# Attention passes over the edges: from two steps in one slot to three overlapping steps, on one core

**Profile.** One profiled execution on the slowest core, in us unless ns is written; L12 is line 12 of the kernel. 1 busy time (PEld: TensorE's weight loads), 2 busy tenths in 40 slices (PEclk: granted clock), 3 DMA queues, 4 the chain that ended last, 5 costly groups with the idle time before them and its releaser, 6 DMA issues. The chain is left out here.

```text
span 6496.2 us, 75470 instructions
## 1 busy us (share of the span) xinstructions
PE 4626.9 (71%) x19533; PEld 3217.3 (50%) x19533; DVE 3573.5 (55%) x11156; ACT 1709.5 (26%) x5806; POOL 2952.5 (45%) x3095
## 2 busy tenths in 40 slices
PE   2978878885493996775692778639567774877568
PEld 1645656664472443444351555437445553555355
DVE  8867757665144225555006777711157775777732
ACT  1921111110231110001111444313234443444312
POOL 3777747774203007771103766220357651766200
PEclk9989989995796997775896777659767776677659
DMA  2024444441562333331322444226434441434200
GB/s 84 19 81 119 118 99 118 118 118 30 169 207 70 147 142 113 105 105 29 105 68 68 128 116 118 46 76 201 136 117 124 116 100 59 127 110 113 44 9 20
DMA packets 302018, 649.05 MB, mean 100 GB/s; under 512 B 63289, under 2 KB 176314, under 8 KB 297978
## 3 DMA queue, kind: packets, MB, share of 16 engines
q0 software_dynamic: 144448, 384.05, 22.3%
q1 hardware_dynamic: 157242, 261.20, 11.7%
HBM read 512.22 MB, written 132.80 MB: 99 GB/s over the span
## 5 line engine op out<-in xcount | busy, mean ns | idle before, releaser
L1896 POOL DMA_INDIRECT gat_edges_got<-wide_table,gat_edges_index x1248 | 1208.9, 969 | 778.7 <-DVE gat_edges_index L1914 404.3
L2107 PE MATMUL gat_edges_agg<-gat_edges_got,gat_edges_hot 128*128 128x260 f32 x2496 | 1020.2, 555 | 350.4 <-DVE gat_edges_got L1978 251.7
L797 POOL DMA_INDIRECT sage_edges_got<-rows_table,sage_edges_index x832 | 790.0, 949 | 323.8 <-issue 251.0
L2107 PEld LDWEIGHTS gat_edges_agg<-gat_edges_got,gat_edges_hot 128*128 128x128 f32 x2496 | 608.5, 269 | 632.6 <-DVE gat_edges_got L1978 278.0
L2061 ACT ACTIVATE gat_edges_got<-gat_edges_got 128x64 f32<-128x64 f32 x3120 | 753.3, 334 | 0.1
L852 PE MATMUL sage_edges_agg<-sage_edges_got,sage_edges_hot 128*128 128x260 f32 x1664 | 536.5, 435 | 159.0 <-DVE sage_edges_hot L813 87.9
L797 POOL DMA_INDIRECT rel_edges_got<-related_table,rel_edges_index x416 | 393.9, 947 | 524.7 <-SPq L74 398.3
L1988 DVE TENSOR_TENSOR AGG<-AGG,gat_edges_agg 128x260 f32 x1248 | 529.3, 424 | 50.1 <-PE gat_edges_agg L2107 27.9
L852 PE MATMUL rel_edges_agg<-rel_edges_got,rel_edges_hot 128*128 128x256 f32 x832 | 342.0, 523 | 142.7 <-DVE rel_edges_hot L811 68.7
L852 PEld LDWEIGHTS sage_edges_agg<-sage_edges_got,sage_edges_hot 128*128 128x128 f32 x1664 | 292.2, 206 | 281.7 <-DVE sage_edges_hot L813 180.0
L839 DVE TENSOR_TENSOR AGG<-AGG,sage_edges_agg 128x260 f32 x832 | 349.4, 420 | 143.1 <-PE sage_edges_agg L852 137.9
(11 more groups left out here) (477 smaller groups left out, 7574.2 us busy)
## 6 DMA issues: line engine op xcount, KB each, us to landing
related_table<-rel_outs SPq DMA_DIRECT2D x25, 2048.0 KB, 6.3
gat_edges_cold<-cold_hot SPq DMA_DIRECT2D x78, 512.0 KB, 3.9
ffn_experts_w1s<-in_L_ffn_W_dram SPq DMA_DIRECT2D x64, 512.0 KB, 4.6
ffn_experts_w2s<-in_L_ffn_W_dram SPq DMA_DIRECT2D x64, 512.0 KB, 5.8
gat_edges_got<-wide_table,gat_edges_index POOLq DMA_INDIRECT x1248
ffn_experts_rows<-taken_rows SPq DMA_DIRECT2D x64, 256.0 KB, 2.7
made_rows<-ffn_experts_outs POOLq DMA_DIRECT2D x64, 256.0 KB, 5.3
sage_edges_got<-rows_table,sage_edges_index POOLq DMA_INDIRECT x832, 2.8
```

The source lines that it names most:

```text
L797: gp.indirect_dma_start(out=got[:, r, 0:D], out_offset=None, in_=table, in_offset=bass.IndirectOffsetOnAxis(ap=index[:, r:r + 1], axis=0)) ...
L1896: gp.indirect_dma_start(out=got[:, k, :], out_offset=None, in_=table, in_offset=bass.IndirectOffsetOnAxis(ap=index[:, k:k + 1], axis=0)).t ...
L2107: nc.tensor.matmul(agg[:, c % BANKS, 0:TW], hot[:, c % RING, :], rows_of(b, k), start=True, stop=True).then_inc(summed, 1)
```

**Timings so far.**

| what | us |
|---|---|
| median of 3 runs | 6506.86 (6504.13 to 6515.39) |
| the profiled execution | 6497.76 |
| its span | 6496.2 |
| busy PE / DVE / POOL / ACT | 4626.9 / 3573.5 / 2952.5 / 1709.5 |
| first attention stage over the edges, 3547 to 4180 | 633 |
| second, 4763 to 5402 | 639 |
| third, 5480 to 6129 | 649 |

**Task.**

```python
def _gat_layer(h, W, al, ar, b, src, dst, n_nodes, n_heads, d, residual):
    feat = (h @ W).reshape(n_nodes, n_heads, d)          # 4 heads of 64
    el = jnp.einsum('nhd,hd->nh', feat, al)
    er = jnp.einsum('nhd,hd->nh', feat, ar)
    e = el[src] + er[dst]
    e = jnp.where(e > 0, e, NEG_SLOPE * e)               # slope 0.2
    emax = jax.ops.segment_max(e, dst, num_segments=n_nodes)
    ex = jnp.exp(e - emax[dst])
    denom = jax.ops.segment_sum(ex, dst, num_segments=n_nodes)
    alpha = ex / jnp.where(denom[dst] > 0, denom[dst], 1.0)
    msg = alpha[:, :, None] * feat[src]
    rst = jax.ops.segment_sum(msg, dst, num_segments=n_nodes)
    if residual:
        rst = rst + h.reshape(n_nodes, n_heads, d)
    ...
```

**Patch.** The pass over a block becomes three steps in three loops. In loop b the totals of block b, the maxima to the scores of block b+1 and the turning and first half of the maxima of block b+2 are interleaved chunk by chunk. DVE's functions `largest`, `fall` and `weigh` are cut into single operations that stand between adds, each with its wait for the forerunner (`me.wait()`) in front instead of behind. DVE scales three chunks instead of six, ACT thirteen instead of ten. PSUM has four banks for totals instead of three. The three bf16 parts are summed by PE in PSUM (48 products of 8 columns instead of 16 of 24), and DVE's reduction is gone. The hot ring holds three blocks instead of two and lies in XN. As XN's rows are lost by that, the input of `gat2` is stored to a DRAM tensor `aside` in its terms stage (`also`, which was there and unused) and is loaded back by SP at the start of its output stage, in front of the bias.

```diff
@@ -1815,17 +1815,17 @@
-    RQ, BANKS = 4, 3
-    RING = 2 * CB
+    RQ, BANKS = 4, 4
+    RING = 3 * CB
...
-    BY_DVE = (0, 3, 6, 9, 12, 15)
+    BY_DVE = (4, 8, 12)
...
+    QUARTER = CB // 4
...
-        hot = st.sb("hot", [P, RING, P])
+        hot = m.XN[:, :, :].rearrange("p t d -> p (t d)")[:, 0:RING * P].rearrange("p (r n) -> p r n", n=P)
@@ -1882,6 +1881,9 @@
+        def found_of(b):
+            return found[:, b % 2, 0:CB * 2 * HEADS].rearrange("p (k j) -> p k j", j=2 * HEADS)
@@ -1926,68 +1929,106 @@
+            def local_largest(b):
+                me.wait()
+                v.wait_ge(maxima_in, b + 1)
+                me.count(v.tensor_tensor(by_chunk(seen, b % 2), maxima_of(b).rearrange("p (k h) -> p k h", h=HEADS),
+                                         m.absent[:, b * CB:(b + 1) * CB].unsqueeze(2).broadcast_to([P, CB, HEADS]), ALU.add))
+
+            def grow(b):
...
             def weigh(b):
-
+                v.wait_ge(found_in, b + 1)
+                me.count(v.tensor_tensor(score[:, b % 2, :, :], terms(b), found_of(b)[:, :, 0:HEADS], ALU.add))
...
-                me.step(v.tensor_reduce(both[:, :, :], found[:, u, 0:CB * PARTS * 2 * HEADS].rearrange("p (k s j) -> p k j s", s=PARTS, j=2 * HEADS),
-                                        AX, ALU.add))
...
@@ -2003,43 +2044,65 @@
+            for b in range(-2, NBT):
+                old, mid, new = b >= 0, 0 <= b + 1 < NBT, b + 2 < NBT
...
+                for k in range(CB):
+                    if old:
+                        if k in (0, 4, 8):
+                            scale(b, k + 4)
+                        add(b, k, windows)
+                    if mid:
+                        if k == 4:
+                            local_largest(b + 1)
+                        if k == 5:
+                            spread_back(b + 1)
+                        if k == 6:
+                            leak(b + 1)
+                        if k == 7:
+                            first_rest(b + 1)
+                        if k == 8:
+                            third_part(b + 1)
+                        if k == 9 and b >= 0:
+                            carried_leak(b + 1)
+                        if k == 10 and b >= 0:
+                            fall_at_most(b + 1)
+                        if k == 12:
+                            weigh(b + 1)
+                        if k == 13:
+                            below(b + 1)
+                    if new and k == 14:
+                        top(b + 2)
+                    if old:
+                        make_hot(b * CB + k + RING)
+                    if mid:
+                        if k == 4:
+                            grow(b + 1)
+                        if k == 5:
+                            with_there(b + 1)
...
+                    if new and k == 10:
+                        rising(b + 2)
+                if old and b + RQ < NBT:
+                    indices(b + RQ)
@@ -2077,26 +2139,26 @@
             def find(b):
...
                 for k in range(CB):
-                    ins = nc.tensor.matmul(found[:, b % 2, k * wide:(k + 1) * wide], cold[:, b % 2, k, :],
-                                           parts[:, b % 2, k, :, :].rearrange("p s j -> p (s j)"), start=True, stop=True)
+                    for s in range(PARTS):
+                        ins = nc.tensor.matmul(found_of(b)[:, k, :], cold[:, b % 2, k, :], parts[:, b % 2, k, s, :],
+                                               start=(s == 0), stop=(s == PARTS - 1))
@@ -2111,28 +2173,29 @@
+            pe.wait_ge(there_in, 4)
+            for b in range(-2, NBT):
+                old, mid, new = b >= 0, 0 <= b + 1 < NBT, b + 2 < NBT
+                for k in range(CB):
+                    if old:
+                        total(b, k)
+                    if mid and k == 0:
+                        local_maxima(b + 1, 2)
+                    if mid and k == 1:
+                        local_maxima(b + 1, 3)
+                    if new and k == 9:
+                        turn_terms(b + 2)
+                    if mid and k == 11:
+                        find(b + 1)
+                    if new and k == 12:
+                        turn_back(b + 2)
+                    if new and k == 15:
+                        local_maxima(b + 2, 0)
+                        local_maxima(b + 2, 1)
@@ -2141,10 +2204,15 @@
         @block.sync
         def _(sp):
+            if residual is not None:
+                for g in range(NI):
+                    sp.dma_start(residual[:, g * U:(g + 1) * U, :],
+                                 aside[g * U * P:(g + 1) * U * P, :].rearrange("(t p) d -> p t d", p=P)).then_inc(residual_in[g], 16)
             if spread:
                 spread.load(sp)
@@ -2169,6 +2237,7 @@
                 if residual is not None:
+                    v.wait_ge(residual_in[g], 16)
                     me.step(v.tensor_tensor(here, here, residual[:, part, :], ALU.add))
@@ -2201,9 +2270,10 @@
-        attention_terms(nc, m, name + "_terms", source, weight, transposed, to_source, to_destination, wide)
+        attention_terms(nc, m, name + "_terms", source, weight, transposed, to_source, to_destination, wide,
+                        (residual, m.aside) if residual is not None else None)
```

More of the change, by code:

```diff
@@ L1916, in make_hot @@
             def make_hot(c):
-                v.tensor_scalar(hot[:, c % RING, :], m.iota[:, :], m.local[:, c:c + 1], None, ALU.is_equal).then_inc(hot_in, 1)
+                if c < NC:
+                    v.tensor_scalar(hot[:, c % RING, :], m.iota[:, :], m.local[:, c:c + 1], None, ALU.is_equal).then_inc(hot_in, 1)
             def rising(b):
@@ L1941, in largest, with with_there @@
+            def with_there(b):
+                u = b % 2
+                me.wait()
                 if b == 0:
                     v.wait_ge(there_in, 4)
-                me.step(v.tensor_tensor(pair[:, u, :, HEADS:], by_chunk(most, u), there[:, here, :], ALU.add))
-                me.step(v.scalar_tensor_tensor(out=pair[:, u, :, HEADS:], in0=pair[:, u, :, HEADS:], scalar=0.2, in1=pair[:, u, :, HEADS:],
-                                               op0=ALU.mult, op1=ALU.max))
-                v.wait_ge(pair_in, b + 1)
@@ L1947, in largest @@
[L1947 to L1950, removed]
-            def fall(b):
[L1954 to L1958, removed]
+                me.count(v.tensor_tensor(pair[:, u, :, HEADS:], by_chunk(most, u), there[:, b * CB:(b + 1) * CB, :], ALU.add))
@@ new lines, in leak, with first_part, first_rest @@
+            def leak(b):
+                u = b % 2
+                me.wait()
+                me.count(v.scalar_tensor_tensor(out=pair[:, u, :, HEADS:], in0=pair[:, u, :, HEADS:], scalar=0.2, in1=pair[:, u, :, HEADS:],
+                                                op0=ALU.mult, op1=ALU.max))
+            def first_part(b):
+                me.wait()
+                v.wait_ge(pair_in, b + 1)
+                me.count(v.tensor_copy(parts[:, b % 2, :, 0, :], pair[:, b % 2, :, :]))
+            def first_rest(b):
+                me.wait()
+                me.count(v.tensor_tensor(rest[:, :, :], pair[:, b % 2, :, :], parts[:, b % 2, :, 0, :], ALU.subtract))
@@ new lines, in second_part, with third_part, carried @@
+            def second_part(b):
+                me.wait()
+                me.count(v.tensor_copy(parts[:, b % 2, :, 1, :], rest[:, :, :]))
+            def third_part(b):
+                me.wait()
+                v.tensor_tensor(parts[:, b % 2, :, 2, :], rest[:, :, :], parts[:, b % 2, :, 1, :], ALU.subtract).then_inc(parts_in, 1)
+            def carried(b):
+                u, c = b % 2, b * CB
+                me.count(v.scalar_tensor_tensor(out=drop[:, u, :], in0=seen[:, u, :, 0], scalar=m.new[:, c:c + 1], in1=there[:, c, :],
+                                                op0=ALU.add, op1=ALU.add))
@@ L2015, in _ @@
                     first = heads(m.AGG, windows[0])
[L2016 to L2040, removed]
@@ L2143, in attention_out @@
         own, low_in, exp_in = st.sem("own"), st.sem("low_in"), st.sem("exp_in")
+        residual_in = [st.sem(f"residual_in{g}") for g in range(NI)] if residual is not None else None
         block = st.block()
```

142 lines of the change are left out of this document (70 added, 72 removed).

**Estimate beforehand.** The serial order of work bound the kernel, with POOL's 20.3 us a block as floor. Floor gain 207 less 9.2 a stage gives 179, less 9 for the reload 170: 6328 profiled, 6337 us median; range 6285 to 6450.

**Effect.** The kernel now needs 2.9% less time.

Before 6505.49 us (median of 4, run beside it), after 6317.04 us (median of 4, 6314.19 to 6318.88): ratio 0.9711, 95% interval 0.9695 to 0.9726. The profiled execution after took 6314.19 us with a span of 6312.6. Of the 183.6 us between the two spans the three attention stages give 193.7, from their first gather to the first instruction of the output stage: 575.7, 574.1 and 574.7 us now, against 631.7, 638.1 and 648.4. The last output stage takes 9.2 back.

What follows compares the result with a forecast made beforehand.

Steps and rivals of the forecast that it cites:

- POOL as the floor: Attention stages: POOL's gathers with their issue pauses take 20.3 us a block, which the change can't touch.
- The cycle: New loop, DVE's scale at k = 4 to the next: 18.9 to 23.9 us; 20.7 taken.
- my low-clock sum: PE's part of the cycle after `top`: maxima quarters 7.0, four totals 3.5, hand-overs 0.5 us.
- The landing: End of each attention stage: rows land about 2.5 us after the last gather.
- Find: PE's 48 products per block: 1.6 us taken, bounds 0.6 to 3.5 us.
- ACT's three more chunks: Scaling in the loop: 52 activations take 12.5 us instead of 9.65, hidden; without cover 2.9 us a block.
- the old 3.36 us wait: Old slot: PE idles 3.36 us at the first total until DVE has scaled chunk 0; forecast to vanish.
- The store and the reload: Third layer's residual: store out costs 0; reload delays the output stage's reciprocal 9 us (2 to 12).
- The clock: PE's granted clock in attention stages, called the one weak term; old mean 0.71 used for PE's share of the cycle.
- the floor's 6309: Rival: clock rises, cycle is 18.9 us, POOL never idle, 198 us gained, 6309 us; chance 0.18.
- the slower case: Rival: PE at low clock throughout and idle for `top`, loop 24.0 us, time 6562 us; chance 0.06.
- the case of no effect: Rival: cycle through `top` and maxima comes to 23.2 us, gain spent, 6507 us; chance 0.04.

Runs made afterwards that it cites:

- the two runs with 12 gathers: Changed kernel and kernel before, each gathering 12 of a block's 16 chunks from the fifth block on, part of the computation left out: 6194.4 and 6494.31 us.
- The order alone: Changed kernel's order with the old parts (six scales on DVE, three banks, 16 products, DVE's reduction): 6395.67 us, ratio 0.982 to the kernel before.
- The run with 12 gathers: Changed kernel gathering only 12 of a block's 16 chunks from the fifth block of a stage on, part of the computation left out: 6194.4 us.

**Why the prediction was right, step by step.**

Forecast 6337, measured 6317, inside the range; the 20 us between are 13.6 of the sum and 6.2 of the offset: I added 9.1 us from the profiled execution to the median, the new kernel's median lies 2.9 above its own.

- **POOL as the floor.** 20.3 forecast, 20.2 measured; shown by the two runs with 12 gathers. The 404.3 us of idling read at the start say less than the 41 inside a stage: 253.2 of the same kind are left after, nearly all of it before a stage's first gather.
- **The cycle.** I took 20.7, above POOL; it is 18.7, under the low end of my 18.9 to 23.9. This is the term that was mis-sized: the forecast slip of 9.2 us a stage didn't come. The run with 12 gathers shows its two parts without POOL's pace. From the scale at k = 4 to the end of `top` it takes 9.6 us in the mean of 69 loops, not 12.9: with the operations' waits under adds, my "ceiling" for DVE was far too high. From there to the next loop's scale at k = 4 it takes 9.0 us, not 8.2. The two errors partly cancelled. Two loops of that run on DVE, then the two stretches from `top` to scale (columns as in the earlier trace rows):

```profile
3854.30 0.42 DVE L2028 TENSOR_TENSOR gat_edges_got<-gat_edges_got 128x256 f32<-128x256 f32 x1
...
3863.70 0.21 DVE L1934 TENSOR_TENSOR gat_edges_tops<-gat_edges_turned,ends 128x64 f32<-128x64 f32 x1
...
3872.87 0.42 DVE L2028 TENSOR_TENSOR gat_edges_got<-gat_edges_got 128x256 f32<-128x256 f32 x1
...
3882.57 0.22 DVE L1934 TENSOR_TENSOR gat_edges_tops<-gat_edges_turned,ends 128x64 f32<-128x64 f32 x1
...
3894.18 0.42 DVE L2028 TENSOR_TENSOR gat_edges_got<-gat_edges_got 128x256 f32<-128x256 f32 x1
```

```profile
3863.91:3872.87 8.96, 8.90 (x43) 8.07 (x44) 3.98 (x15) 8.96 (x38) 5.68 (x6) 0.65 0.33 91
3882.78:3894.18 11.40, 11.34 (x43) 10.38 (x44) 4.13 (x15) 11.40 (x49) 7.57 (x8) 0.50 0.31 84
```

The stretch is 8.96 us long at a granted clock of 0.65, and 11.40 at 0.50, near the 11.0 of my low-clock sum; the high-clock sum of 6.0 was not reached in any loop (7.3 the shortest). So the loops are uneven, and my sign of being right, all rows 20.3 to 21.2 us apart, came true for the mean alone.

- **The landing.** 2.5 us forecast, 9.2, 8.5 and 8.4 measured for the last blocks of the three stages. I scaled the landing of the first block, and never asked what the last one reads. Before, the last block was gathered at 4117.9 and turned only at 4140.65, so no wait for it stood in the old profile. But with no gather being issued any more, the DMA engines were still busy at a share of 0.80 (in the whole stage 0.41):

```profile
4118.00:4127.00 9.00, 5.67 (x25) 4.36 (x25) 6.93 (x22) 6.81 (x29) 0.00 (x0) 0.81 0.80 66
```

The late landing took back 6.7 us of the first stage, 6.0 and 5.9 of the others. From there to the end of the stage: 40.2 us against 39.6. The gathers themselves ran 526.1 us a stage instead of 528.3.

- **Find.** 1.6 forecast, 1.35 to 1.47 measured. My upper bound of 3.5 does not follow from its own terms: 32 more products at 0.12 us give 3.8 on top of the 0.6. Its benefit, the reduction gone, is not in the time of this kernel at all (6313 with the reduction).
- **ACT's three more chunks.** Hidden, as forecast (343 of 576 us busy). That the first scales have to leave DVE, I had not seen: the list names only the old 3.36 us wait, and gives it to the order. The order alone leaves some 0.9 us of it in most loops.
- **The store and the reload.** The first table store comes 14.0 us after the second spread load (5322.13, 5336.17), 13.7 before, with the store of `aside` between them (5322.61): a cost of next to nothing; the reciprocal's wait rose from 2.29 to 11.53, 9.2 against 9.
- **The clock.** It stayed where it was: 0.71 over the stage, 0.72 in the steady loops, with PE's busy share up from 0.76 (483 of 633 us) to 0.84 (483 of 576). By the rule of the Trainium skill that I had set against the earlier trace rows ("TensorE: Matmul & The Clock Gate", Why this matters for your kernels: keep TensorE continuously busy) the clock would have risen. The trace does not bear that out for the gaps closed here; some are left, so the rule itself is not tested. The floor was reached without it.
- **The rivals.** The time lies nearer to the floor's 6309 than to the forecast: the loops did run at POOL's pace, though not by a faster clock, as that rival had it, and the landing took a part back. Of the others, PE does wait for `top` at a loop's end, as the slower case says and as I had named a sign of being wrong: 16 times in the first stage, 12.8 us in all, a price inside POOL's time. In the case of no effect, 2.9 x 69 is 200, not 198; nothing hangs on it.

**What to carry to other kernels.**

When a loop comes under the pace of its gathers, further trimming of it is worth nothing until the gathers change: take the pace-setter away in an experiment, and see what the loop's own cycle is. Work that the other engine needs first in a loop must not stand in a queue behind that loop's preparations. And look at what the last block of a padded list reads, and at what stands ahead of a small load in its queue: both were cheaper to mend than anything inside the loop, some 47 us together.

**What the runs showed of the hardware.**

Gathers of one and the same row are slow, and fill the DMA engines while they move little. Of after, a steady stretch and the 15 us up to the landing of the first stage's last block (its gathers were issued until 4076.4); in the second fence, with the padding on different rows, the 15 us up to the last gather of that stage. The last columns are clock, DMA share and GB/s:

```profile
3785.00:3800.00 15.00, 13.03 (x89) 10.21 (x88) 11.05 (x49) 9.43 (x41) 11.35 (x13) 0.77 0.44 119
4070.00:4085.00 15.00, 6.82 (x22) 5.40 (x21) 6.23 (x24) 7.63 (x32) 4.83 (x6) 0.73 0.90 76
```

```profile
4060.00:4075.00 15.00, 13.96 (x71) 11.41 (x68) 9.86 (x37) 12.09 (x52) 11.34 (x13) 0.77 0.46 141
```

0.90 of the engines' time for 76 GB/s, against 0.46 for 141. And PE, busy 378 of 420 us of the steady loops, was granted 0.72 there, a mix of its two levels of 1.2 and 2.4 GHz: in the loop shown, 1.00 from 3792 to 3802 and 0.50 from 3804 to 3810.
